# Cross-attention and routed experts on one core: the two middle batches written out, with buffers of their own

## What was changed

The hardware loop over batches 1 and 2 becomes a Python loop, so both are written out in the program of every engine, and register values in waits and addresses become constants. The rows, one-hot choices and slots get 4 sets of buffers, one for each batch; the three waits ahead of the rows in norm2 go. The destination numbers, which the loop wrote anew in each batch, are written once at the start for all four. The semaphore increments that stood between an instruction and a wait on a register (`stand_alone`) go where the loop went.

```diff
--- before.py
+++ after.py
@@ -21,23 +21,13 @@
 
 
     def __init__(self, eng, sem):
-        self.eng, self.sem, self.base, self.local, self.loop = eng, sem, 0, 0, None
+        self.eng, self.sem, self.count = eng, sem, 0
 
     def link(self, ins):
 
-        self.local += 1
+        self.count += 1
         ins.then_inc(self.sem, 1)
-        value = self.base + self.local
-        self.eng.wait_ge(self.sem, value if self.loop is None else self.loop + value)
-
-    def enter(self, round_, per_round):
-        self.base += self.local
-        self.local, self.loop, self.per = 0, round_ * per_round, per_round
-
-    def leave(self, rounds):
-        assert self.local == self.per, (self.local, self.per)
-        self.base += rounds * self.per
-        self.local, self.loop = 0, None
+        self.eng.wait_ge(self.sem, self.count)
 
 
 def build(nc, x, ctx_in, mask, wq, bq, wk, bk, wv, bv, wo, bo, wr, rb, w1, w2, out, slots, pairs):
...
@@ -141,8 +130,8 @@
         eps_sb = sb("eps_sb", [P, 1])
         warm = sb("warm", [P, 512], BF16)
 
-        rows1 = [sb(f"rows1_{i}", [P, TT, RW]) for i in range(2)]
-        rows2 = [sb(f"rows2_{i}", [P, TT, RW]) for i in range(2)]
+        rows1 = [sb(f"rows1_{i}", [P, TT, RW]) for i in range(B)]
+        rows2 = [sb(f"rows2_{i}", [P, TT, RW]) for i in range(B)]
         padrows = sb("padrows", [P, RW])
         x2nT = sb("x2nT", [P, TT * P])
         lgx = sb("lgx", [P, TT, E1 + 2])
@@ -150,14 +139,14 @@
         top = sb("top", [P, TT, 8])
         topi = sb("topi", [P, TT, 8], U32)
         lsum = sb("lsum", [P, TT, 1])
-        oh = [sb(f"oh{i}", [P, TT, 2, E1]) for i in range(2)]
+        oh = [sb(f"oh{i}", [P, TT, 2, E1]) for i in range(B)]
         prod = sb("prod", [P, TT, 2, E1])
         chosen = sb("chosen", [P, TT, E1], BF16)
         nextrow = sb("nextrow", [P, E1])
         rk_sb = sb("rk_sb", [P, TT + 2, E1])
         lg_sb = sb("lg_sb", [P, TT, E1])
         rank = sb("rank", [P, TT, E1])
-        slot = [sb(f"slot{i}", [P, TT, 2], U32) for i in range(2)]
+        slot = [sb(f"slot{i}", [P, TT, 2], U32) for i in range(B)]
         g8 = sb("g8", [P, TT, 2])
         part8 = sb("part8", [P, TT, D])
         iota9i, iota9 = sb("iota9i", [P, E1], I32), sb("iota9", [P, E1])
@@ -274,33 +263,33 @@
 
         def part(r):
 
-            if isinstance(r, int) and r >= B - 1:
+            if r >= B - 1:
                 return B - 1, range(TT - 1, TT) if r == B else range(TT - 1)
             return r, range(TT)
 
+        def stage(r):
+
+            return "tail" if r >= B - 1 else "last" if r == B - 2 else "mid"
+
         def buf(r):
 
-            return int(isinstance(r, int) and r >= B - 1)
+            return min(r, B - 1)
 
         def x2n_fills(r):
 
-            if isinstance(r, int) and r == B:
+            if r == B:
                 return [(FILLS["x2n'"], [TT - 1])]
             _, tiles = part(r)
             return [(FILLS["x2n"] + h, list(tiles)[2 * h:2 * h + 2]) for h in range(2)]
 
         def router_fill(r, what):
 
-            if not isinstance(r, int):
-                return fill("mid", r + 1, FILLS[what])
-            if r < B - 1:
-                return fill("last", r + 1, FILLS[what])
-            return fill("tail", B, FILLS[what + "'" if r == B else what])
+            return fill(stage(r), r + 1, FILLS[what + "'" if r == B else what])
 
         def slots_of(r):
 
             _, tiles = part(r)
-            return slice(tiles[0], tiles[-1] + 1), TT if isinstance(r, int) and r == B else 0
+            return slice(tiles[0], tiles[-1] + 1), TT if r == B else 0
 
         def stand_alone(eng):
 
@@ -311,7 +300,7 @@
 
             for t in range(TT):
                 step("first", 0, t)
-            with eng.Fori(1, B - 1) as n:
+            for n in range(1, B - 1):
                 for t in range(TT):
                     step("mid", n, t)
             for t in range(TT):
@@ -460,37 +449,32 @@
                 pool.tensor_tensor(o, v, bo_sb[:, :].unsqueeze(1).to_broadcast([P, TT, D]),
                                    ALU.add).then_inc(xb_ready, 1)
 
-            def destinations(m, ready):
-
-                to = dest[:, bass.ds(m * TT * 2, TT * 2)].rearrange("p (t c) -> p t c", c=2)
-                for c, rows in enumerate((rows1[buf(m)], rows2[buf(m)])):
-                    pool.tensor_copy(rows[:, :, D + 1:D + 2].bitcast(I32), to[:, :, c:c + 1]).then_inc(ready, 1)
+            def destinations(m):
+
+                to = dest[:, m * TT * 2:(m + 1) * TT * 2].rearrange("p (t c) -> p t c", c=2)
+                for c, rows in enumerate((rows1[m], rows2[m])):
+                    pool.tensor_copy(rows[:, :, D + 1:D + 2].bitcast(I32), to[:, :, c:c + 1]).then_inc(dest_ready, 1)
 
             def prepare(m):
 
                 pool.wait_ge(row_ready, m + 1)
-                stand_alone(pool)
-                pool.tensor_copy(rows2[0][:, :, 0:D], rows1[0][:, :, 0:D]).then_inc(rowb_ready, 1)
-                destinations(m, rowb_ready)
+                pool.tensor_copy(rows2[m][:, :, 0:D], rows1[m][:, :, 0:D]).then_inc(rowb_ready, 1)
 
             def send(r):
 
                 k, tiles = buf(r), part(r)[1]
-                if k:
-                    pool.wait_ge(dest_ready, 2)
+                if r >= B - 1:
                     pool.wait_ge(row2_ready, r - B + 2)
                 else:
-                    pool.wait_ge(rowb_ready, (r + 1) * 3)
-                    stand_alone(pool)
+                    pool.wait_ge(rowb_ready, r + 1)
                 pool.wait_ge(slot_ready, r + 1)
-                stand_alone(pool)
                 for t in tiles:
                     for c, rows in enumerate((rows1[k], rows2[k])):
                         pool.indirect_dma_start(
                             slots, bass.IndirectOffsetOnAxis(ap=slot[k][:, t, c:c + 1], axis=0),
                             rows[:, t, :], None, bounds_check=ROWS - 1,
                             oob_is_err=False).then_inc(sent[t], 16)
-                        if isinstance(r, int) and r >= B - 1:
+                        if r >= B - 1:
                             pool.sem_inc(pace, 1)
 
             def identity(m):
@@ -511,9 +495,11 @@
             for b in range(B):
                 xb(b)
             pool.wait_ge(consts, 14)
-            destinations(B - 1, dest_ready)
+            for b in range(B):
+                destinations(b)
+            pool.wait_ge(dest_ready, 2 * B)
             stage_k(1)
-            with pool.Fori(1, B - 1) as n:
+            for n in range(1, B - 1):
                 stage_k(n + 1)
                 prepare(n - 1)
                 send(n - 1)
@@ -587,7 +573,7 @@
             def norm2_again(r):
 
                 for t in part(r)[1]:
-                    i = act.activation(rows2[1][:, t, 0:D], base_sb[:, ((B - 1) * TT + t) * D:((B - 1) * TT + t + 1) * D],
+                    i = act.activation(rows2[B - 1][:, t, 0:D], base_sb[:, ((B - 1) * TT + t) * D:((B - 1) * TT + t + 1) * D],
                                        ACT.Identity, bias=shift2[:, t:t + 1], scale=rstd2[:, t:t + 1])
                 i.then_inc(row2_ready, 1)
 
@@ -596,11 +582,6 @@
                 m, tiles = part(r)
                 act.wait_ge(shift_ready, r + 1)
                 for t in tiles:
-                    if not isinstance(r, int) or 0 < r < B - 1:
-                        act.wait_ge(sent[t], m * 32)
-                        if t == 0:
-                            act.wait_ge(base_ready, m)
-                            act.wait_ge(rowb_ready, m * 3)
                     i = act.activation(rows1[buf(r)][:, t, 0:D], base_sb[:, bass.ds((m * TT + t) * D, D)],
                                        ACT.Identity, bias=shift2[:, t:t + 1], scale=rstd2[:, t:t + 1])
                 i.then_inc(row_ready, 1)
...
@@ -1125,11 +1102,9 @@
                 dve.wait_ge(t_used, router_fill(r, "lg")[0] + 1)
                 link(dve.tensor_tensor(lgx[:, ts, 0:E1], lg_sb[:, ts, :],
                                        rb_sb[:, :].unsqueeze(1).to_broadcast([P, w, E1]), ALU.add))
-                stand_alone(dve)
                 for t in part(r)[1]:
                     i = dve.max(top[:, t, :], lgx[:, t, 0:E1])
                 link(i)
-                stand_alone(dve)
                 for t in part(r)[1]:
                     i = dve.max_index(topi[:, t, :], top[:, t, :], lgx[:, t, 0:E1])
                 dve.tensor_copy(lgx[:, ts, E1:E1 + 2], top[:, ts, 0:2])
@@ -1196,19 +1171,7 @@
                 if t == 3 and kind != "first":
                     place(n - 1)
 
-            def steps():
-                for t in range(TT):
-                    step("first", 0, t)
-                chain_at = chain.local
-                with dve.Fori(1, B - 1) as n:
-                    chain.enter(n - 1, LINKS)
-                    for t in range(TT):
-                        step("mid", n, t)
-                    chain.leave(B - 2)
-                for t in range(TT):
```

(8 more changed lines are left out.)

## What the kernel has to compute

```python
def _L0_xattn_ref(query, key, value, key_padding_mask, Wq, bq, Wk, bk, Wv, bv, Wo, bo):
    B, S, D, H = (4, 256, 128, 16)
    DH = D // H
    b, nq, _ = query.shape
    nk = key.shape[-2]
    q = (query @ Wq + bq).reshape(b, nq, H, DH).transpose(0, 2, 1, 3)
    k = (key @ Wk + bk).reshape(b, nk, H, DH).transpose(0, 2, 1, 3)
    v = (value @ Wv + bv).reshape(b, nk, H, DH).transpose(0, 2, 1, 3)
    scores = jnp.einsum('bhqd,bhkd->bhqk', q, k) / np.sqrt(DH)
    mask = key_padding_mask[:, None, None, :]
    scores = jnp.where(mask, -jnp.inf, scores)
    w = jax.nn.softmax(scores, axis=-1)
    attn = jnp.einsum('bhqk,bhkd->bhqd', w, v)
    attn = attn.transpose(0, 2, 1, 3).reshape(b, nq, H * DH)
    return attn @ Wo + bo

def _L0_ffn_ref(x, router_w, router_b, w1, w2):
    TOP_K = 2
    E = w1.shape[0]
    logits = x @ router_w + router_b
    probs = jax.nn.softmax(logits, axis=-1)
    top_v, top_i = jax.lax.top_k(probs, TOP_K)
    gates = jnp.sum(jax.nn.one_hot(top_i, E + 1, dtype=x.dtype) * top_v[..., None], axis=-2)
    h = jax.nn.gelu(jnp.einsum('btd,edf->ebtf', x, w1), approximate=False)
    y = jnp.einsum('ebtf,efd->ebtd', h, w2)
    out = jnp.einsum('bte,ebtd->btd', gates[..., :E], y) + gates[..., E:] * x
    return out
x = x + _L0_xattn_ref(_layernorm(x, axis=-1), ctx_1024, ctx_1024, mask_BxS2_bk0, ...)
x = x + _L0_ffn_ref(_layernorm(x, axis=-1), L0_ffn_router_w, L0_ffn_router_b, L0_ffn_w1, L0_ffn_w2)
return x
```

## Where the time went without the edit

| what | value |
|---|---|
| time before | 248.22 us, median of 3 (246.12 to 250.09) |
| the profiled execution | span 246.9 us; the page gives it no other time, and the three timed runs stand above |
| PE busy | 202.2 us (82%) |
| DVE busy | 151.3 us (61%) |
| ACT busy | 101.3 us (41%) |
| POOL busy | 101.6 us (41%) |
| instructions | 5665 |
| chain of waits, by engine | PE 52%, DVE 16%, issue 10%, POOL 9%, ACT 6%, DMA 4% |

### Profiler output for the unedited kernel

The page is one execution under the profiler, slowest core; times in us unless marked ns, Lnnn a source line. Parts: engine busy times, 40 slices in busy tenths (PEclk is TensorE's granted clock), DMA queues, the critical chain, the costliest instruction groups (busy, mean ns, idle before and its releaser), DMA issues.

```text
span 246.9 us, 5665 instructions
## 1 busy us (share of the span) xinstructions
PE 202.2 (82%) x1517; PEld 169.0 (68%) x1518; DVE 151.3 (61%) x496; ACT 101.3 (41%) x209; POOL 101.6 (41%) x147
## 2 busy tenths in 40 slices
PE   7796799999998769986975485999999999999300
PEld 2444488877876649766874231998999999999300
DVE  3599949778887816896764650554545554545135
ACT  2421556578647455555745310222333222332000
POOL 8168001000207820376137679354454544555400
PEclk9889779999999967999979587999999999999955
DMA  3608992000001100010001141222222222220088
GB/s 99 169 0 343 300 315 77 3 1 0 4 1 38 37 0 0 16 42 19 3 12 49 39 127 41 58 66 67 74 60 60 74 63 69 60 59 9 0 259 251
DMA packets 20131, 18.28 MB, mean 74 GB/s; under 512 B 3207, under 2 KB 16576, under 8 KB 20111
## 3 DMA queue, kind: packets, MB, share of 16 engines
q1 hardware_dynamic: 16687, 13.91, 19.5%
q0 software_dynamic: 2272, 3.75, 4.7%
q10 hardware_dynamic: 1152, 0.37, 0.6%
HBM read 10.54 MB, written 8.43 MB: 77 GB/s over the span
## 4 chain that ended last, share of the span: by engine, by line
PE 52%; DVE 16%; issue 10%; POOL 9%; ACT 6%; DMA 4%; POOLq 1%; SPq 0%; DVEq 0%; ACTq 0%
PE ps_s L959 14%; PE ps_av L832 8%; PE ps_av L968 7%; PE ps_o L968 7%; POOL slots L489 6%; PE ps_t L823 4%; PE ps_s L735 3%; DMA pair_sb<-pairs 3%; PE ps_s L799 2%; PE ps_t L950 2%; DVE sc L1096 2%; DVE mx L1092 2%; PE ps_t L874 1%; ACT rows L604 1%; ACT xn_sb L578 1%
## 5 line engine op out<-in xcount | busy, mean ns | idle before, releaser
L534 POOL DMA_INDIRECT pairs<-yg,xg x39 | 38.2, 980 | 39.7 <-DVE yg L1256 36.8
L489 POOL DMA_INDIRECT slots<-rows,slot x32 | 31.8, 993 | 38.0 <-issue 18.4
L714 ACT ACTIVATE hT<-ps_s 128x512 f32<-128x512 f32 x39 | 23.3, 597 | 57.8 <-PE ps_s L959 57.8
L959 PE MATMUL ps_s<-xgT,w_now 128*128 128x128 f32 x312 | 41.6, 276 | 0.1
L832 PEld LDWEIGHTS ps_av<-vbd,exT 128*128 128x128 f32 x320 | 40.6, 205 | 1.4 <-issue 1.4
L832 PE MATMUL ps_av<-vbd,exT 128*128 128x99 f32 (+1 forms) x320 | 41.6, 286 | 0.0
L959 PEld LDWEIGHTS ps_s<-xgT,w_now 128*128 128x128 f32 x312 | 37.9, 192 | 0.4 <-DVE xgT L1242 0.3
L1092 DVE TENSOR_REDUCE mx<-ps_s 128x8 f32<-128x616 f32 x32 | 25.3, 792 | 9.6 <-PE ps_s L799 9.1
L1249 DVE COPY w_now<-w_sb 128x512 f32 x39 | 17.3, 445 | 19.0 <-issue 15.5
L823 PE MATMUL ps_t<-ident,ex 128*128 128x128 f32 x160 | 26.3, 299 | 1.3 <-ACT ex L678 1.1
L1096 DVE TENSOR_TENSOR sc<-ps_s,mx 128x616 f32<-128x616 f32 x32 | 25.6, 799 | 1.3
(11 more groups left out here) (162 smaller groups left out, 252.0 us busy)
## 6 DMA issues: line engine op xcount, KB each, us to landing
xg<-slots SPq DMA_DIRECT2D x39, 65.0 KB, 1.9
pairs<-zeros SPq DMA_DIRECT2D x4, 512.0 KB, 4.4
w_sb<-in_L_ffn_w SPq DMA_DIRECT2D x1, 2048.0 KB, 11.7
pair_sb<-pairs SPq DMA_DIRECT2D x3, 512.0 KB, 5.3
x_sb<-in_x SPq DMA_DIRECT2D x4, 256.0 KB, 7.1
out<-out_sb SPq DMA_DIRECT2D x3, 256.0 KB, 2.9
pairs<-yg,xg POOLq DMA_INDIRECT x39, 2.2
slots<-rows,slot POOLq DMA_INDIRECT x32, 2.3
```

The source lines that it names most:

```text
L489: pool.indirect_dma_start(slots, bass.IndirectOffsetOnAxis(ap=slot[k][:, t, c:c + 1], axis=0), rows[:, t, :], None, bounds_check=ROWS - 1, ...
L534: pool.indirect_dma_start(pairs, bass.IndirectOffsetOnAxis(ap=xg[:, u, D + 1:D + 2].bitcast(U32), axis=0), yg[:, u % 4, :], None, bounds_c ...
L714: act.activation(hT[:, u % 2, :], ps_h[u % 2], ACT.Gelu).then_inc(h_used, 1)
L959: m = pe.matmul(ps_h[par][:, P * c:P * (c + 1)], w1_now[:, par, P * c:P * (c + 1)], xgT[:, par, :], start=True, stop=True)
```

## A guess before measuring

The prediction took the kernel as bound by the tile chain through TensorE, ScalarE and VectorE, running twice over GpSimd. Gains of 3.9 + 1.9 + 2.5 + 0.3 = 8.6 us led to 239.8 us, range 236.3 to 243.4 us.

## Timing with the edit

Change in run time: -4.3%.

The time falls from 249.16 to 236.28 us (medians of 4 runs each, 246.12 to 251.25 before and 235.75 to 236.83 after), a ratio of 0.957 with a 95% interval of 0.952 to 0.963. The prediction was 239.8 us with 236.3 to 243.4, so the time lies at the lower edge of the range, and by either reading the gain is larger than the sum of 8.6 us.

The account below looks back on a forecast made before the run.

Parts of the forecast that it names:

- the sum of 8.6 us: Whole forecast gain, all on the path: 3.9 + 1.9 + 2.5 + 0.3 us.
- The two waits: norm2 of batches 1 and 2 waiting for GpSimd to free shared row buffers: own buffers save 3.9 and 1.9 us.
- all behind them moved forward: Sends of batch 3, experts and final sum start from there and only move forward, so the whole 8.6 us counts.
- The clock behind the long stop: Batch 1, norm2 to slots: without the 3.9 us stop it goes as batch 0 does, 2.5 us less.
- room for its sends: GpSimd keeps 8 sends per batch but has room: idle 8.92 us before its first send of batch 1.
- the term of 0.3 us for the loop's turns and register waits: The loop's own turns and register waits, taken to give 0.3 us of the gain.
- The way to no gain: GpSimd's sends: run-once code delays first passes about 2.4 us, three times on the chain; near 247 us; within 2%: 0.15.

## Review

### Why the prediction had the way right and the size too small

The main cause of the gain is that TensorE no longer stands for GpSimd. In the kernel before, the second norm of batches 1 and 2 waited 3.90 and 1.88 us until GpSimd had sent the batch before and added its pass-through part; after the change neither wait exists. With this goes the clock behind the longer stop: TensorE worked there for 6.2 us at a granted clock of 0.50, and norm to slots took 13.85 us where batch 0 took 11.34 us. These are 5.8 + 2.5 = 8.3 us of the 12.05 us by which, in one profiled execution of each kernel, the stretch from GpSimd's second key block to its last send became shorter (108.36 to 96.31 us). A run in which everything was written out but the buffers and waits were shared again had the stops back (1.87 and 2.16 us) and took 243.4 us (241.82 to 245.73), against 236.28 us. With TensorE kept at work through these stops, on matmuls whose results are not used, the kernel took 241.25 us, the clock stayed at 1.00 behind both, and that stretch was longer than in the changed kernel by 4.16 us, for 3.99 us of stops. But ending the stops is not enough: with buffers of their own, and so without these waits, but with the loop kept on VectorE and ScalarE, the stretch was 102.65 us, 5.7 us shorter than before, and the kernel took 243.13 us. The gain takes the writing out as well.

Point by point:

- The two waits, forecast at 3.9 and 1.9 us, went as forecast, and all behind them moved forward.
- The clock behind the long stop, forecast at 2.5 us, came back: the logits of batch 1 fell from 1.97 to 1.10 us and norm to slots from 13.85 to 11.10 us, of which batch 0, without a stop, gained 0.24 us too.
- GpSimd had room for its sends, as forecast: it still stood idle for 7.5 us ahead of batch 1's.
- The step that failed is the term of 0.3 us for the loop's turns and register waits. Outside the two stops and the clock behind the longer one, the stretch became 12.05 - 8.3 = 3.75 us shorter. With the increments on VectorE put back alone, the stretch was 1.5 us longer, the first part of it. The second is TensorE's clock in the tail: from the norm of batch 3 to its repetition on ScalarE it took 3.10 us before (129.32 to 132.42) and 2.22 us after (117.83 to 120.05), with a mean granted clock of 0.66 between 126 and 131 us before and 1.00 between 105 and 119 us after, 0.9 us. In the three kernels that keep the loop on VectorE and ScalarE this took 3.10 to 3.42 us, in the four that do not 2.21 or 2.22 us. The other 1.4 us are not separated; the loop's register work is a likely place, which was not tried alone.
- The split of the gain failed with that term. The prediction laid 8.3 us to the buffers and 0.3 us to the loop, but once the stops were gone the loop on VectorE and ScalarE still held 6.3 us of the stretch (102.65 against 96.31 us), its increments and the slower clock behind its turn and in the tail included. That the stops and the clock can be counted in full rests on the loop going with them.
- The sum was not carried over exactly: 248.22 - 8.6 is 239.6 us, where 239.8 us was forecast.
- The way to no gain was told with the wrong sign. It took the 3.35 us between slots and first send in the loop's first pass for a price of code that runs once. It was the loop that had it: with GpSimd alone written out the send followed after 1.03 us, the long stop fell from 3.90 to 1.50 us, and the kernel took 243.14 us against 247.79 us. So 2.4 of the 3.9 us that the prediction laid to the shared buffers came from GpSimd's loop, which made the buffers come free late. Own buffers end the wait that this delay lengthened, and writing out removes the delay itself; the gains overlap there.
- A part of the change is worth less than one reads off the stops: GpSimd written out alone gave 243.14 us, everything written out with shared buffers 243.4 us, own buffers with loops kept on VectorE and ScalarE 243.13 us, each a ratio of 0.985 to the kernel before, and the whole change 236.28 us, a ratio of 0.957. Each part left TensorE stops with slower stretches behind them: 1.50 us of waiting for GpSimd in the first and two short waits for VectorE (0.50 and 0.64 us) at the turn of the loop in the third, with the granted clock at 0.72 over 6 us behind either, and 1.87 and 2.16 us in the second, with 0.56 and 0.50 in the longest execution.

### What to carry to other kernels

Where a stop of TensorE is read in a trace, price the slower stretch behind it as well, and look for all that feeds the stop: a late start on the engine that frees the buffer can be most of it. Count what a loop form adds between linked instructions on the engine that the chain passes through (here 0.1 us for a semaphore increment set between two of VectorE's), and not only its turns. When two parts of a change act on one stop, what each brings alone need not add up to what they bring together: here each brought about a third.

### What the runs showed of the hardware

- TensorE's clock fell behind shorter stops than the profile of before had led me to expect. There it stayed at 1.00 behind 1.88 us. With GpSimd alone written out it fell behind 1.50 us (mean 0.72 over 6 us), and with everything written out but the buffers shared it fell, in the longest execution, behind 1.87 and 2.16 us (0.56 over 6.7 us and 0.50 over 6.5 us). There norm to slots of batch 1 took 14.01 us, and 11.10 us with the clock held at 1.00 through the same stop, so a stop of nearly the same length can cost nothing more or 2.9 us more. That may be why the kernel with stops spreads over 5.1 us and the one without over 1.1 us; this was not tried by itself. The Trainium skill, "TensorE: Matmul & The Clock Gate", section "What's actually happening", says that the gate judges activity at its own pace, which does not restart with the kernel. By that rule equal stops can end differently, and the traces agree, with 1.00 behind 1.88 us in the one kernel and 0.56 behind 1.87 us in the other.
- In the first pass of GpSimd's hardware loop 3.35 us lay between slots and first send, in the second pass 0.99 us, and written out, for batch 0, 1.01 to 1.04 us. An instruction packet moves at about 71.4 us, inside that gap, and none in the 1.01 us of the kernel after; that the sends waited for it was not tried. The Trainium skill, "Runtime: NRT & Kernel Launch", section "Instruction fetch mechanics", says that a taken branch to code that is not at hand has to wait for a fetch. No run here shows such a fetch as the cause.
